# An attention and feed-forward kernel: probabilities times values, and three output blocks, in another order

## The chip, the cores and the metric

The kernel runs as one program on the eight cores of a Trainium2 chip. Each core computes half the rows of one batch entry; the cores exchange nothing. The time is that of the slowest core in microseconds of the device, the median of several executions. A core's engines are TensorE (PE; PEld is its weight load), VectorE (DVE), ScalarE (ACT), GpSimd (POOL) and SyncE (SP); each has its own queue of instructions, which it works off in order, and they wait for each other by semaphores. DMAs are issued from SP, ACT and POOL and move data on 16 DMA engines that the core's queues share.

## The reference

```python
xn = _layernorm(x, axis=-1)                        # x: 4 x 2048 x 4096
c_q = xn @ w_q_down                                # 1536 wide
q_nope, q_rope = c_q @ w_q_up_nope, c_q @ w_q_up_rope   # 32 heads of 128 and 64
c_kv, k_rope = xn @ w_kv_down, xn @ w_k_rope       # 512 and 64 wide, the same for all heads
q_rope, k_rope = _apply_rope(q_rope, ...), _apply_rope(k_rope, ...)
scores = (q_nope . w_uk) . c_kv + q_rope . k_rope  # / sqrt(192), causal
probs = softmax(scores)
out = (probs . c_kv) . w_uv                        # per head; heads side by side, 4096 wide
s = out @ w_out
w = qweight * scales + scaled_zeros                # 4096 x 4096, scales per 128 columns
g = _silu(xn @ w.T + bias)
x = x + s * g
```

This is the reference in short form: its einsums are written as products here, and only what is computed is kept.

## The kernel before

A core has 1024 rows of its own, in 8 tiles of 128, and all 2048 keys. It works in stages: normalise and transpose the rows and make the latents `c_kvT`; make `c_qT`; attention, head after head; then, for eight blocks of 512 output columns, the product with `w_out` (L1196) and that with the dequantised `w` (L1216), which are multiplied and added to x.

Attention is written out by hand as one order for each engine, and the change is in these orders. For each head h:

- TensorE projects the **next** head's queries (`queries_first`, `queries_second`: 12 products each), its keys (`keys`: 4 times 4 products) and, for two heads at a time, the rotary queries (`queries_rotary`, 12 products for each head). It projects a quarter of the values of the next four heads (`values_next`: 4 times 4). All of these pass through the banks `ps_p` (two, used in turn) and `ps_q`, and ACT copies them out; `p_cp` counts the copies of `ps_p`.
- `scores(h, k)` for the 12 segments of `SEG`: a tile of 128 rows against up to 1024 keys. Tiles 0 to 3 are one segment, tiles 4 to 7 two (diagonal part, then the first 1024 keys). There are two score buffers `ps_s`, so score k waits for exponential k - 2 (`e_done`).
- DVE masks and takes the minimum of the negated scores (`maximum`, L961 to L971), ACT the exponential (`exponentials`, L1083) into `P[i]`, DVE divides by the sum (`normalise`). SP then transposes `P[i]` by DMA into `PT0` (tiles 0 to 3) and `PT1` (tiles 4 to 7): 12 DMAs a head. `pt_ld[i]` tells of their landing, and the next head's exponential into `P[i]` waits for it too.
- `product_first` (L839: 8 products of `PT0` with the values) and `product_second` (L852: 16 of `PT1`, in two halves of 8) make the head's output in the one bank `ps_o`. ACT copies it to `o_sb` (`keep_product`), and POOL stores it to `oT_scr` (`store`, L707). In the text, **the late product** is `product_second` of the head before.
- POOL's queue holds, for each head: the two stores, then two or three blocks of `wout_c`, rewritten as bf16 into `wo_scr` (L720), and in every even head the weights of the pair after next (`load_pair`, L693 to L697), in every fourth head those of the values (`load_quad`, L701). It works through them in this order, each store waiting for its copy (`o_cp`).

Where the orders stood: product_second of head h - 1 came behind scores 5 and 6 of head h, product_first of head h behind score 9, and the values' projections behind scores 7, 8, 10 and 11.

At the end POOL loads three blocks of `wo_scr` into `wo_r` and ACT, already behind head 30, the outputs of heads 0 to 15 into `oT[0]` and `oT[1]`. `after_attention` waits for all 64 stores; behind it stand the loads of the other heads' outputs and of the normalised rows `xnT` (both on ACT's queue, L637 and L642), the first rows of x (L1231), and the transposes of the dequantised weights on SP.

## Time and profile before

| | us |
|---|---|
| median of 3 runs | 2659.4 (2649.35 to 2668.53) |
| the profiled execution | 2654.69 |
| its slowest core (core 1), span | 2653.1 |
| the other cores' spans | 2595.3 to 2652.0 |
| TensorE busy (matmuls) | 2175.4, 82% |
| DVE busy | 1307.1, 49% |
| ACT busy | 788.0, 30% |

All rows are of core 1. Times in a timeline count from the start of the span. Attention runs from 488.5 (first exponential) to 1680.5 us (end of the last). The page's PEclk and the windows' PEclk are the share of TensorE's full clock that was granted, on average over the stretch; at any moment it is 1.00 (2.4 GHz) or 0.50 (1.2 GHz). "DMA share" is the mean busy share of the 16 DMA engines. In a timeline the bracket gives the engine's idle time ahead of an instruction and what ended it; matmuls overlap, so a group's length is more than its number times the time from one to the next. SPq and ACTq are instructions by which these engines issue DMAs: their length is the time for which the engine is held.

### The profile page before, as it was taken

Reading aid. Unit: us, or ns where it says so; the run is one execution under the profiler, and the core shown is the slowest. Engines: PE = TensorE matmul, PEld = TensorE weight load, DVE = VectorE, ACT = ScalarE, POOL = GpSimd, SP = SyncE. Lnnn points to the kernel's source line nnn. Section 1 sums busy time; section 2 is a strip of 40 time slices with the busy share of each in tenths; the row PEclk is TensorE's granted clock in tenths of the full one; section 3 lists DMA queues with packets and bytes.
Section 4 is the critical chain, followed back from the end, with each engine's and each line's share of the span. In section 5 each row is a group of like instructions: output and inputs, shape, how many; then the busy total and the mean of one; then the engine's idle time right before and its main releaser. Section 6 shows DMA issues by size and latency. Waiting matters only on the chain.

```text
span 2653.1 us, 34240 instructions; the slowest of 8 cores (2595.3 to 2653.1 us)
## 1 busy us (share of the span) xinstructions
PE 2175.4 (82%) x10880; PEld 1050.9 (40%) x10880; DVE 1307.1 (49%) x3270; ACT 788.0 (30%) x1512; POOL 143.7 (5%) x270
## 2 busy tenths in 40 slices
PE   1878999877776787677777785789999899999996
PEld 1666644333332333333333332334444344444442
DVE  3554100666664766666666685333344343444443
ACT  3454100544443554444445554100010000000100
POOL 0000010000000000000000000000000000000000
PEclk9988999988888988888889997899999999999998
DMA  9436743377787777787788768897986979797695
GB/s 218 162 136 193 167 82 57 51 121 119 129 113 118 120 103 130 126 120 124 122 135 127 132 119 177 220 287 139 208 196 153 196 161 201 153 220 172 165 199 122
DMA packets 519343, 397.78 MB, mean 150 GB/s; under 512 B 455040, under 2 KB 458240, under 8 KB 505856
## 3 DMA queue, kind: packets, MB, share of 16 engines
q1 hardware_dynamic: 464688, 220.33, 41.6%
q0 software_dynamic: 24992, 120.60, 25.1%
q10 hardware_dynamic: 29488, 54.67, 8.0%
q8 instruction: 91, 1.49, 0.3%
q14 instruction: 84, 0.69, 0.1%
HBM read 331.52 MB, written 67.11 MB: 150 GB/s over the span
## 4 chain that ended last, share of the span: by engine, by line
PE 51%; SPq 13%; DMA 13%; DVE 12%; issue 5%; ACT 3%; ACTq 3%; DVEq 0%; POOLq 0%
PE ps_c L1216 16%; SPq L1164 13%; PE ps_c L1196 10%; PE ps_cq L594 6%; DMA PT<-P 5%; PE ps_o L852 5%; PE ps_kv L536 4%; DMA wo_r<-wo_scr 4%; DVE m_part L961 3%; PE ps_p L804 2%; DVE m_diag L971 2%; PE ps_s L821 2%; PE ps_s L825 2%; DMA x_t<-x_own 2%; PE ps_q L747 2%
## 5 line engine op out<-in xcount | busy, mean ns | idle before, releaser
L1196 PE MATMUL ps_c<-wo_r,oT 128*128 128x512 bf16 x2048 | 454.1, 384 | 24.8 <-DMA wo_r<-wo_scr 21.4
L1216 PE MATMUL ps_c<-wg_r,xnT 128*128 128x512 bf16 x2048 | 445.3, 380 | 11.5 <-ACT s_keep L1253 9.1
L661 DVE TENSOR_SCALAR w_nat<-q_st,sz_sb 128x128 bf16<-128x128 int32 x1024 | 267.4, 339 | 221.7 <-DMA wg_r<-w_nat 221.6
L852 PE MATMUL ps_o<-PT,vq 128*128 128x512 bf16 (+3 forms) x512 | 139.7, 431 | 260.3 <-DMA PT<-P 260.2
L1083 ACT ACTIVATE P<-ps_s,m_diag 128x256 bf16<-128x256 f32 (+3 forms) x256 | 203.6, 795 | 439.6 <-DVE m_diag L971 435.0
L1196 PEld LDWEIGHTS ps_c<-wo_r,oT 128*128 128x128 bf16 x2048 | 201.6, 99 | 277.0 <-issue 44.5
L1216 PEld LDWEIGHTS ps_c<-wg_r,xnT 128*128 128x128 bf16 x2048 | 200.3, 98 | 256.5 <-issue 17.9
L968 DVE TENSOR_TENSOR ps_s<-ps_s,mask_s 128x256 f32<-128x256 f32 x256 | 109.7, 428 | 286.5 <-PE ps_s L825 286.1
L821 PE MATMUL ps_s<-kn,qn 128*128 128x512 bf16 (+1 forms) x640 | 192.0, 365 | 52.0 <-ACT P L1083 51.8
L971 DVE TENSOR_REDUCE m_diag<-ps_s 128x1 f32<-128x256 f32 (+3 forms) x256 | 211.2, 825 | 28.2 <-DVE ps_s L968 2.3
L1083 ACT ACTIVATE P<-ps_s,m_all 128x1024 bf16<-128x1024 f32 x128 | 142.7, 1115 | 182.4 <-DVE m_all L965 182.4
L825 PE MATMUL ps_s<-kr,qr 128*128 128x512 bf16 (+1 forms) x640 | 191.9, 365 | 0.0
L852 PEld LDWEIGHTS ps_o<-PT,vq 128*128 128x128 bf16 x512 | 54.7, 116 | 337.9 <-issue 321.6
L594 PE MATMUL ps_cq<-xnT_own,wqd_cb 128*128 128x512 bf16 x768 | 165.9, 379 | 0.0
L1259 ACT ACTIVATE g_t<-ps_c 128x512 f32<-128x512 f32 x64 | 38.2, 597 | 428.5 <-DVE ps_c L1279 428.5
L961 DVE TENSOR_REDUCE m_part<-ps_s 128x1 f32<-128x1024 f32 x128 | 156.0, 1219 | 19.3 <-PE ps_s L825 18.4
L1290 DVE TENSOR_TENSOR x_t<-s_keep,x_t 128x512 f32<-128x512 f32 x64 | 43.4, 689 | 232.9 <-DMA x_t<-x_own 232.9
L1253 ACT COPY s_keep<-ps_c 128x512 f32<-128x512 f32 x64 | 35.5, 601 | 374.8 <-PE ps_c L1196 317.8
L794 PE MATMUL ps_p<-c_kvT,wkv_bf 128*128 128x512 bf16 x512 | 131.4, 379 | 0.1
L804 PE MATMUL ps_p<-wkv_bf,c_kvT 128*128 128x512 bf16 x512 | 130.1, 379 | 0.0
L821 PEld LDWEIGHTS ps_s<-kn,qn 128*128 128x128 bf16 x640 | 61.1, 99 | 152.6 <-issue 105.7
L594 PEld LDWEIGHTS ps_cq<-xnT_own,wqd_cb 128*128 128x128 bf16 x768 | 75.1, 98 | 90.4
(87 smaller groups left out, 2207.2 us busy)
## 6 DMA issues: line engine op xcount, KB each, us to landing
q_st<-q_c SPq DMA_DIRECT2D x62, 1024.0 KB, 7.0
xa<-x_full SPq DMA_DIRECT2D x16, 2048.0 KB, 10.1
...
```

Of the source, the lines that this page charges most:

```text
L594: mm = pe.matmul(ps_cq[m % 2 * 2 + t][:], wqd_cb[m % 5][:, K * 128:(K + 1) * 128], xnT_own[:, K * NT + t * 512:K * NT + t * 512 + 512], st ...
L661: op = ve.tensor_scalar(out=w_nat[b % 2][:, w:w + 128], in0=q_st[b % 2][:, w:w + 128], scalar1=sz_sb[oc % 2][:, col:col + 1], scalar2=sz_s ...
L804: mm = pe.matmul(ps_p[u % 2][:], c_kvT[:, K * SEQ + c * 128:K * SEQ + c * 128 + 128], wuvT_bf[q % 2][:, K * 512:K * 512 + 512], start=(K = ...
L821: pe.matmul(ps_s[n % 2][:, c:c + cw], qn[h % 2][:, i * 128:i * 128 + 128], kn[h % 2][:, k0 + c:k0 + c + cw], start=True, stop=False)
L825: mm = pe.matmul(ps_s[n % 2][:, c:c + cw], qr[h // 2 % 2][:, i * 128:i * 128 + 128], kr[h % 2][:, k0 + c:k0 + c + cw], start=False, stop=True)
L852: mm = pe.matmul(ps_o[:, a:512], vq[h // 4 % 2][:, v0:v0 + 128], PT1[h % 2][:, c * 512 + a:c * 512 + 512], start=(c == 0), stop=(c == 9))
L961: ve.tensor_reduce(m_part[:, c:c + 1], ps_s[n % 2][:], axis=AX.X, op=ALU.min).then_inc(m_red, 1)
L971: ve.tensor_reduce(m_diag[:, c:c + 1], ps_s[n % 2][:, 0:w], axis=AX.X, op=ALU.min).then_inc(m_rdy, 1)
L1083: ac.activation(P[i][:, k0:k0 + w], ps_s[n % 2][:, 0:w], AF.Exp, bias=m[:, c:c + 1], scale=-1.0, accum_out=e_sum[:, c:c + 1]).then_inc(e_d ...
L1164: sp.dma_start_transpose(out=PT_q[:, 0:8, :], in_=Pj[:, 0:1024]).then_inc(pt_ld[i], 16)
L1196: mm = pe.matmul(ps_c[rt][:], oT[K // 8][:, r0:r0 + 128], wo_r[b % 3][:, k * 512:k * 512 + 512], start=(K == 0), stop=(K == 31))
L1216: mm = pe.matmul(ps_c[rt][:], xnT[K // 8][:, r0:r0 + 128], wg_r[b % 3][:, k * 512:k * 512 + 512], start=(K == 0), stop=(K == 31))
```

## The change

For each head h, TensorE now does, between its scores: the rotary queries (behind scores 0 and 1), product_first of head h - 1 (behind score 2), keys, queries, and only behind scores 8 and 9 the two halves of product_second of head h - 1; the values' four projections come last. ACT's copies, DVE's rotary work and POOL's stores follow that order: POOL now stores both halves of head h - 1 in head h, and none in head 0. The buffers of `ps_p` are used in another sequence (keys 0 first, then the queries). At the end, the products of the first three blocks of `w_out` with rows 0 to 6 of 8 (84 matmuls, `project_first`) stand ahead of both products of head 31; `ps_c[7]` is the bank of `ps_o`, so row 7 follows behind the last copy. The loop of the next stage starts with the fourth block.

```diff
--- before.py
+++ after.py
@@ -713,8 +713,8 @@
             load_quad(1)
             for h in range(H):
                 if h >= 1:
+                    store(h - 1, 0)
                     store(h - 1, 1)
-                store(h, 0)
                 if h < 30:
                     for b in range(64 * h // 30, 64 * (h + 1) // 30):
                         gp.dma_start(out=wo_scr[b // 8, b % 8], in_=wout_c[b // 8, b % 8]).then_inc(wc_st, 16)
@@ -733,6 +733,7 @@
                     gp.wait_ge(wc_st, 16 * 64)
                     for b in range(3):
                         load_out_weights(gp, b)
+            store(H - 1, 0)
             store(H - 1, 1)
         @blk.tensor
@@ -879,53 +880,72 @@
                 pe.wait_ge(p_cp, keys_kept(h))
                 pe.wait_ge(qr_done, 2 * (h // 2) + 2)
                 scores(h, 0)
+                if rope:
+                    queries_rotary(p, t, 0, 6)
+                scores(h, 1)
+                if rope:
+                    queries_rotary(p, t, 6, 12)
+                scores(h, 2)
+                if h >= 1:
+                    product_first(h - 1)
                 if nxt:
-                    queries_first(h + 1, u, 0, 6)
-                scores(h, 1)
-                if nxt:
-                    queries_first(h + 1, u, 6, 12)
-                scores(h, 2)
-                if nxt:
-                    keys(h + 1, u + 1, 0)
-                if rope:
-                    queries_rotary(p, t, 0, 4)
+                    keys(h + 1, u, 0)
                 scores(h, 3)
                 if nxt:
-                    keys(h + 1, u + 2, 1)
-                if rope:
-                    queries_rotary(p, t, 4, 8)
+                    queries_first(h + 1, u + 1, 0, 6)
                 pe.wait_ge(q1_cp, h + 1)
                 scores(h, 4)
                 if nxt:
+                    queries_first(h + 1, u + 1, 6, 12)
+                scores(h, 5)
+                if nxt:
+                    keys(h + 1, u + 2, 1)
+                    queries_second(h + 1, 0, 4)
+                scores(h, 6)
+                if nxt:
                     keys(h + 1, u + 3, 2)
-                if rope:
-                    queries_rotary(p, t, 8, 12)
-                scores(h, 5)
+                    queries_second(h + 1, 4, 8)
+                scores(h, 7)
+                if nxt:
+                    keys(h + 1, u + 4, 3)
+                    queries_second(h + 1, 8, 12)
+                scores(h, 8)
                 if h >= 1:
                     product_second(h - 1, (0, 1, 2, 3, 4, 5, 6, 7))
-                scores(h, 6)
+                scores(h, 9)
                 if h >= 1:
                     product_second(h - 1, (10, 11, 12, 13, 14, 15, 8, 9))
-                if nxt:
-                    keys(h + 1, u + 4, 3)
-                scores(h, 7)
+                scores(h, 10)
                 values_next(h, 0)
-                if nxt:
-                    queries_second(h + 1, 0, 4)
-                scores(h, 8)
                 values_next(h, 1)
-                if nxt:
-                    queries_second(h + 1, 4, 8)
-                scores(h, 9)
-                product_first(h)
-                scores(h, 10)
+                scores(h, 11)
                 values_next(h, 2)
-                if nxt:
-                    queries_second(h + 1, 8, 12)
-                scores(h, 11)
                 values_next(h, 3)
+
+
+
+            def project_first(rt, b):
+                for k in range(4):
+                    K = b * 4 + k
+                    r0 = K % 8 * NT + rt * 128
+                    mm = pe.matmul(ps_c[rt][:], oT[K // 8][:, r0:r0 + 128],
+                                   wo_r[b][:, k * 512:k * 512 + 512], start=(K == 0), stop=False)
+                return mm
+
+            pe.wait_ge(e_done, 12 * H)
+            pe.wait_ge(p_cp, keys_kept(H - 1))
+            pe.wait_ge(q1_cp, H)
+            for b in range(3):
+                pe.wait_ge(or_ld[b // 2], 16)
+                pe.wait_ge(wo_ld[b], 16)
+                for rt in range(7):
+                    project_first(rt, b)
+            product_first(H - 1)
             product_second(H - 1, (0, 1, 2, 3, 4, 5, 6, 7))
             product_second(H - 1, (10, 11, 12, 13, 14, 15, 8, 9))
+            pe.wait_ge(o_cp, 2 * H)
+            for b in range(3):
+                project_first(7, b).then_inc(wo_used, 1)
         @blk.vector
         def _(ve):
@@ -1012,21 +1032,21 @@
                 maximum(h, 1)
                 normalise(h, 0)
                 maximum(h, 2)
+                if rope:
+                    rotate_products(h + 2, 0)
                 normalise(h, 1)
                 maximum(h, 3)
+                if rope:
+                    rotate_products(h + 2, 1)
                 normalise(h, 2)
                 maximum(h, 4)
                 normalise(h, 3)
+                if rope:
+                    rotate_sum(h + 2)
                 maximum(h, 5)
-                if rope:
-                    rotate_products(h + 2, 0)
                 maximum(h, 6)
                 normalise(h, 4)
-                if rope:
-                    rotate_products(h + 2, 1)
                 maximum(h, 7)
-                if rope:
-                    rotate_sum(h + 2)
                 maximum(h, 8)
                 normalise(h, 5)
                 maximum(h, 9)
@@ -1103,34 +1123,34 @@
                 u = first_kept(h)
                 exponentials(h, 0)
                 exponentials(h, 1)
+                exponentials(h, 2)
+                if h >= 1:
+                    keep_product(h - 1, 0)
                 if nxt:
-                    keep_queries_first(h + 1, u)
-                exponentials(h, 2)
+                    keep_keys(h + 1, u, 0)
+                exponentials(h, 3)
+                exponentials(h, 4)
                 if nxt:
-                    keep_keys(h + 1, u + 1, 0)
-                exponentials(h, 3)
+                    keep_queries_first(h + 1, u + 1)
+                exponentials(h, 5)
                 if nxt:
                     keep_keys(h + 1, u + 2, 1)
-                exponentials(h, 4)
+                exponentials(h, 6)
                 if nxt:
                     keep_keys(h + 1, u + 3, 2)
-                exponentials(h, 5)
-                exponentials(h, 6)
+                exponentials(h, 7)
+                if nxt:
+                    keep_keys(h + 1, u + 4, 3)
+                    keep_queries_second(h + 1)
+                exponentials(h, 8)
+                exponentials(h, 9)
                 if h >= 1:
                     keep_product(h - 1, 1)
-                if nxt:
-                    keep_keys(h + 1, u + 4, 3)
-                exponentials(h, 7)
+                exponentials(h, 10)
                 keep_values_next(h, 0)
-                exponentials(h, 8)
                 keep_values_next(h, 1)
-                exponentials(h, 9)
-                keep_product(h, 0)
-                exponentials(h, 10)
+                exponentials(h, 11)
                 keep_values_next(h, 2)
-                if nxt:
-                    keep_queries_second(h + 1)
-                exponentials(h, 11)
                 keep_values_next(h, 3)
                 if h == H - 2:
                     after_projections(ac)
@@ -1141,6 +1161,7 @@
                         ac.wait_ge(o_st[g], 16 * 16)
                     load_heads(ac, 0)
                     load_heads(ac, 1)
+            keep_product(H - 1, 0)
             keep_product(H - 1, 1)
         @blk.sync
@@ -1175,19 +1196,13 @@
         @blk.tensor
         def _(pe):
-
-            pe.wait_ge(e_done, 12 * H)
-            pe.wait_ge(p_cp, keys_kept(H - 1))
-            pe.wait_ge(q1_cp, H)
             for oc in range(8):
-                for kb in range(8):
+                for kb in range(3 if oc == 0 else 0, 8):
                     b = oc * 8 + kb
-                    if oc == 0 and kb % 2 == 0:
+                    if oc == 0:
                         pe.wait_ge(or_ld[kb // 2], 16)
                     pe.wait_ge(wo_ld[b % 3], 16 * (b // 3 + 1))
                     for rt in range(8):
-                        if b == 0 and rt == 7:
-                            pe.wait_ge(o_cp, 2 * H)
                         if kb == 0 and oc >= 1:
                             pe.wait_ge(g_silu, 8 * (oc - 1) + rt + 1)
                         for k in range(4):
```

TensorE in the middle of an even head (`PT_1` and `PT_0` are buffers of the two parities of heads; L821 and L825 are one score, L852 the late product, L804 values). Before, from score 5 on, L794 the keys:

```order
L821 MATMUL ps_s<-kn,qn 128x512 x2
L825 MATMUL ps_s<-kr,qr 128x512 x2
L852 MATMUL ps_o<-PT_1,vq 128x512 x8
L821 MATMUL ps_s<-kn,qn 128x512
L825 MATMUL ps_s<-kr,qr 128x512
L852 MATMUL ps_o<-PT_1,vq 128x384 x2
L852 MATMUL ps_o<-PT_1,vq 128x256 x2
L852 MATMUL ps_o<-PT_1,vq 128x128 x2
L852 MATMUL ps_o<-PT_1,vq 128x512 x2
L794 MATMUL ps_p<-c_kvT,wkv_bf 128x512 x4
L821 MATMUL ps_s<-kn,qn 128x512 x2
L825 MATMUL ps_s<-kr,qr 128x512 x2
```

And now, from behind score 8 on (L822 and L826 are one score, L853 the late product, L805 values):

```order
L853 MATMUL ps_o<-PT_1,vq 128x512 x8
L822 MATMUL ps_s<-kn,qn 128x512 x2
L826 MATMUL ps_s<-kr,qr 128x512 x2
L853 MATMUL ps_o<-PT_1,vq 128x384 x2
L853 MATMUL ps_o<-PT_1,vq 128x256 x2
L853 MATMUL ps_o<-PT_1,vq 128x128 x2
L853 MATMUL ps_o<-PT_1,vq 128x512 x2
L822 MATMUL ps_s<-kn,qn 128x512 x2
L826 MATMUL ps_s<-kr,qr 128x512 x2
L805 MATMUL ps_p<-wkv_bf,c_kvT 128x512 x8
L822 MATMUL ps_s<-kn,qn 128x512 x2
L826 MATMUL ps_s<-kr,qr 128x512 x2
```

The late product's two halves moved from behind scores 5 and 6 to behind scores 8 and 9, and the values' projections (two at a time, x8) to behind scores 10 and 11.

TensorE, the end of attention. Before:

```order
L852 MATMUL ps_o<-PT_1,vq 128x512 x8
L852 MATMUL ps_o<-PT_1,vq 128x384 x2
L852 MATMUL ps_o<-PT_1,vq 128x256 x2
L852 MATMUL ps_o<-PT_1,vq 128x128 x2
L852 MATMUL ps_o<-PT_1,vq 128x512 x2
L1176 UNCONDITIONAL_BRANCH
L1196 MATMUL ps_c<-wo_r,oT 128x512 x256
```

And now (L931 is `project_first`, L840 product_first):

```order
L931 MATMUL ps_c<-wo_r,oT 128x512 x84
L840 MATMUL ps_o<-PT_1,vq 128x512
L840 MATMUL ps_o<-PT_1,vq 128x384 x2
L840 MATMUL ps_o<-PT_1,vq 128x256 x2
L840 MATMUL ps_o<-PT_1,vq 128x128 x2
L840 MATMUL ps_o<-PT_1,vq 128x512
L853 MATMUL ps_o<-PT_1,vq 128x512 x8
L853 MATMUL ps_o<-PT_1,vq 128x384 x2
L853 MATMUL ps_o<-PT_1,vq 128x256 x2
L853 MATMUL ps_o<-PT_1,vq 128x128 x2
L853 MATMUL ps_o<-PT_1,vq 128x512 x2
L931 MATMUL ps_c<-wo_r,oT 128x512 x12
```

84 of the first 256 products of the stage moved ahead of the last 24 of attention (product_first and product_second of head 31); 12 stand behind them, and 160 are left for the stage's loop.

ACT, the end of a head, from its last diagonal exponential. Before:

```order
L1083 ACTIVATE P,e_diag<-ps_s,m_diag 128x1024
L1059 CAST vq<-ps_p 128x512
L1050 CAST qn<-ps_q 128x512
L1083 ACTIVATE P,e_rest<-ps_s,m_all 128x1024
L1087 ACTIVATE f_diag<-m_diag,m_all 128x1
L1059 CAST vq<-ps_p 128x512
L1083 ACTIVATE P,e_diag<-ps_s,m_diag 128x256
```

And now, from the copy of the late product on:

```order
L1103 ACTIVATE P,e_diag<-ps_s,m_diag 128x1024
L1079 CAST vq<-ps_p 128x512 x2
L1103 ACTIVATE P,e_rest<-ps_s,m_all 128x1024
L1107 ACTIVATE f_diag<-m_diag,m_all 128x1
L1079 CAST vq<-ps_p 128x512 x2
L1103 ACTIVATE P,e_diag<-ps_s,m_diag 128x256
```

The queries' copy (L1050) has gone ahead, and two casts of values each stand behind the last two tiles' exponentials.

## Rows read from the trace of the kernel before

**Rows 1.** The page, first row.

```profile
span 2653.1 us, 34240 instructions; the slowest of 8 cores (2595.3 to 2653.1 us)
```

**Rows 2.** Waits, all of the span: us in total, times, longest us.

```profile
PE ps_o L852 <- DMA PT<-P: 260.2, 31, 17.0
```

**Rows 3.** Windows: heads 1, 2, 3, 15, 26, 27, 29, 31; heads 1 to 29.

```profile
core 1: us, PE busy (x) PEld busy (x) DVE busy (x) ACT busy (x) POOL busy (x), PEclk, DMA share, GB/s
517.40:563.70 46.30, 28.70 (x133) 12.65 (x132) 24.36 (x57) 18.14 (x41) 2.11 (x4) 0.82 0.81 122
563.70:594.10 30.40, 26.93 (x134) 12.33 (x132) 24.49 (x57) 18.17 (x41) 3.77 (x7) 1.00 0.77 125
594.10:637.80 43.70, 29.69 (x135) 13.26 (x133) 24.58 (x57) 18.28 (x42) 2.24 (x4) 0.84 0.71 118
1061.00:1106.40 45.40, 28.57 (x133) 12.79 (x132) 24.43 (x56) 18.10 (x41) 2.10 (x4) 0.81 0.77 125
1471.60:1500.40 28.80, 27.01 (x133) 12.33 (x132) 24.35 (x56) 18.09 (x41) 3.78 (x7) 1.00 0.75 129
1500.40:1542.60 42.20, 29.45 (x134) 13.09 (x133) 24.55 (x57) 18.22 (x42) 2.11 (x4) 0.84 0.71 122
1572.00:1600.80 28.80, 23.88 (x116) 10.72 (x116) 24.40 (x56) 16.15 (x37) 2.79 (x5) 1.00 0.72 129
1638.20:1680.20 42.00, 17.26 (x60) 6.45 (x60) 18.90 (x43) 13.21 (x30) 2.67 (x5) 0.70 0.78 200
517.40:1600.80 1083.40, 815.04 (x3795) 365.26 (x3793) 709.46 (x1624) 523.03 (x1153) 88.97 (x164) 0.89 0.77 122
```

**Rows 4.** Timeline of TensorE, head 15: start us, length us, instruction, idle time before it.

```profile
1069.62 0.59 PE L825 MATMUL ps_s<-kr,qr 128*128 128x512 bf16 x2
1086.03 3.57 PE L852 MATMUL ps_o<-PT,vq 128*128 128x512 bf16 x8 [15.81 <-DMA PT<-P]
```

**Rows 5.** Timeline of SP, end of head 14 and head 15 (start, length).

```profile
1061.97 20.53 SPq L1164 DMA_TRANSPOSE PT<-P  x1
...
1083.98 5.06 SPq L1161 DMA_TRANSPOSE PT<-P  x4
```

**Rows 6.** Timeline of GpSimd (POOL), end of head 14.

```profile
1057.13 1.50 POOL L720 DMA_DIRECT2D wo_scr<-wout_c  x3
```

**Rows 7.** DMA, 1056 to 1084 us: queue share; issues, median us to landing.

```profile
q0 software_dynamic: 576, 3.15, 75.8%
...
PT<-P SPq DMA_TRANSPOSE x5, 22.5
```

**Rows 8.** DMA issues, all of the span.

```profile
PT<-P SPq DMA_TRANSPOSE x384, 3.2
```

**Rows 9.** Timeline of DVE and ACT, head 15.

```profile
1098.34 1.22 DVE L961 TENSOR_REDUCE m_part<-ps_s 128x1 f32<-128x1024 f32 x1
...
1099.98 1.11 ACT L1083 ACTIVATE P<-ps_s,m_all 128x1024 bf16<-128x1024 f32 x1 [1.31 <-DVE m_all L965]
...
1102.91 0.58 ACT L1059 CAST vq<-ps_p 128x512 bf16<-128x512 f32 x1
```

**Rows 10.** Timeline, end of attention and start of the next stage.

```profile
1680.18 0.28 ACT L1087 ACTIVATE f_diag<-m_diag,m_all 128x1 f32<-128x1 f32 x1
...
1687.16 4.49 PE L852 MATMUL ps_o<-PT,vq 128*128 128x512 bf16 x16 [12.06 <-DMA PT<-P]
...
1691.49 55.42 PE L1196 MATMUL ps_c<-wo_r,oT 128*128 128x512 bf16 x256
...
1695.01 1.01 ACTq L637 DMA_DIRECT2D oT<-oT_scr  x2
...
1696.05 38.35 ACTq L642 DMA_DIRECT2D xnT<-xn_scr  x4
...
1734.43 18.02 ACTq L1231 DMA_DIRECT2D x_t<-x_own  x3
...
1754.56 57.36 PE L1216 MATMUL ps_c<-wg_r,xnT 128*128 128x512 bf16 x256 [7.65 <-ACT s_keep L1253]
```

## Prediction

> **What bounds the kernel now.** I read the page first, then the table of waits. The profiled execution took 2654.7 us, its slowest core spans 2653.1 us [rows 1]; that is 4.7 us below the median of 2659.4 us. The costliest idle time of TensorE is the wait of L852 for the transposes `PT<-P`: 260.2 us in 31 waits, one in each head of attention but the first [rows 2].
>
> Next the heads one by one, each counted from its first exponential to that of the next head [rows 3]. They alternate. Even heads 2 to 26 (13 of them, 30.4 the first, 28.8 the last) have a mean of 31.4 us, odd heads 3 to 27 (13, 43.7 and 42.2) one of 43.9. DVE is busy 24.4 us in every head, TensorE 27 to 29.7, and head 29, with 3 us less for TensorE, still takes 28.8: a head that waits for nothing is paced by the chain of scores, maximum and exponential, and 28.8 us is its floor. An odd head has 15 us on top, the wait at L852 and some time at the lower clock after it (granted 0.81 in head 15, 1.00 in even heads).
>
> Head 15, from 1061.0, shows where the wait comes from. TensorE was done with its scores at 1070.2 and started the late product at 1086.0 [rows 4]. The transposes of the last tiles of head 14 had been issued up to 1062, but SP sat 20.5 us in one issue, and only after it, at 1084, came those of head 15 at 1.25 us each [rows 5]. GpSimd had begun at 1057.1 to issue its loads [rows 6]: three blocks of output weights and, in even heads alone, the next pair's weights. In the 28 us from 1056 their queue has 75.8% of all sixteen DMA engines, and the transposes beside them land 22.5 us after issue [rows 7] where the median of all is 3.2 [rows 8]. So **the late product can't start before about 25 us into an odd head**, whatever else TensorE does.
>
> **What moves, and its price.** (1) The late product stood behind score 5 and stands behind score 8 now. TensorE has 0.216 us for a unit of 512 columns (256 in 55.4 us [rows 10]). Ahead of the late product there were 15 units of scores and 36 of projections; now 24 of scores and 57 of projections and of the other product: 81 units, 17.5 us. The release stays at 25 us, as GpSimd still issues the loads behind the copy of the late product, at the end of an even head. TensorE then waits some 8 us where it waited 15.8. After the release, head 15 had 20.4 us left [rows 3, 4]. What is left now: the first half of the product, 3.4 us (8 of 512 columns took 3.57 behind the wait [rows 4], twice 0.216 each, 1.2 instead of 2.4 GHz); score 9, 1.1; its minimum and m_all, 1.5; its exponential, 1.2 [rows 9]; score 10 lies beside these, its maximum is 1.7 and its exponential 1.2; score 11 beside these again, minimum and exponential 3.0; the next head's first score, maximum and start of its exponential, 1.3. That is 14.4 us instead of 20.4: 6.0 us in each of 13 odd heads, **78 us**. The ends are 12.9 us (the product at full clock), 98, and 16 us (two more latencies in series), 57. I take 14.4 because the product behind the wait has been seen at the low rate.
>
> The page "TensorE: Matmul & The Clock Gate" of the Trainium skill (section "Why this matters for your kernels") warns that an idle TensorE comes back at the lower clock. By that rule, with which rows 4 agree, the shortened wait still pays it; without it the sum would be 20 us better.
>
> (2) Even heads are 2.6 us above the floor, held by the same transposes behind the odd head's smaller batch, which has output weights and no pair in it. Reached at 17.5 us instead of 11, the late product finds them landed. Against this, the values' four projections now end the head, and the last two wait for casts on ACT (0.58 us [rows 9]) that stand behind exponential 10; this puts the next head's first score about 1 us later. I take 30.0 us, nearest to the floor's rows: 13 x 1.4 = **18 us**. The ends are 28.8 us (34) and 31.4 (nothing). Heads 0, 28 and 29 have nothing to give back and get 0.5 us dearer each: **-1.5**.
>
> (3) The rotary products and sum, 2.8 us of DVE, move from maxima 5 to 8 to maxima 2 to 4. In an odd head part of them lay inside the wait. They still have cover there, since DVE now has the 8 us ahead of the late product; in an even head the sum on the engine is the same. I cost it at nothing; without the cover it is 1 us a head.
>
> (4) Head 1 took 46.3 us [rows 3]. In head 0 GpSimd has no store to wait for any more, so its loads start some 10 us earlier, when head 1's queries and keys are done, and land by 15 us into head 1, ahead of 17.5. It then takes 30 us: **16**; if they start as late as before, 6.
>
> (5) Head 31 (42.0 us [rows 3]) loses the same stretch behind its wait as the odd heads and has no successor's work: 7. Head 30 gets 3. Together **10**; from 5 to 14.
>
> (6) The end. Three blocks (84 products, 18.2 us, 20 with a start at the lower clock) now run between the last exponential (its tail ends at 1680.5) and the products of head 31. Before, TensorE idled there to 1687.2, did 4.5 us of products, and with copy and store landed the next stage's loads started at 1695.0 [rows 10], 14.5 us behind the exponential. Now: 20 + 5.2 for both products with the copy between + 3.5 for the last copy and store = 28.7, so the loads start **14 us later**. Does that matter? ACT is held from 1696.0 to 1752.5 in issuing L642 and L1231, and L1216 has to wait for its first copy: it starts at 1754.6, 59.6 us after the loads, though TensorE was done at 1746.9 [rows 10]. The loads set that time, and they lose no byte. The 96 early products save TensorE 20.8 us that it then spends waiting. Ends: 8 us, if the DMA engines make up some of it, and 20, if the output weights' fourth block, now issued 8 us behind its use, is waited for too.
>
> Sum: 78 + 18 - 1.5 + 16 + 10 - 14 = 106.5 us. 2654.7 - 106.5 = 2548.2, and with the 4.7 us between profiled run and median **2553 us**. The stages before and after stay as they are.
>
> **Rivals.**
> A. The DMA engines become the pace. Over heads 1 to 29 they are busy 77% [rows 3], 58 us of each pair's 75.3; my pair of 67.9 asks for 85%. If the loads stretch, or an odd head's own transposes, begun only behind the release, run into its own batch and hold up the even head, half of the 96 us of (1) and (2) goes: 2601 us. Against it stands that the even head now grants its product 6 us more.
>
> B. Slower: SP's serial queue is the pace. A pair of 75.3 us is 20.5 blocked, 24 issues x 1.25 = 30 [rows 5], and 25 of waiting for normalised tiles or behind the odd head's batch. If those 25 stay, the pair stays, and what the change adds decides: 14 at the end and 1 us in 28 heads for the values, less 16 for head 1: 2659.4 + 26 = 2685 us. It decides once these waits stay above 23 us a pair. Against it: an odd head's tiles 4 and 5 are now normalised ahead of the release, and no longer behind it.
>
> C. The transposes get through beside the loads once heads are shorter. If the release falls below 17.5 us, an odd head takes 30.5: 13 x 5.9 more, 2476 us. Rows 7 speak against it.
> The page "DMA: Bandwidth & Descriptors" of the Trainium skill (section "Queues, rings and completion order") says that an engine takes turns between queue rows packet by packet, which is this rival's mechanism; the landing after 22.5 us shows no fair share of time for the transposes.
>
> **Chances.** The forecast 0.62, A 0.20, B 0.13, C 0.05. Within 1% of the median (2633 to 2686, about what a measurement tells from no change) lie A's poor end and a little of B: 0.07. Slower by over 1%: 0.11, the rest of B, which with dearer values passes its 2685. Faster: 0.82. The ends above give the forecast's own range, 2515 to 2595. The stated range reaches through A and leaves out B and C: 2510 to 2635.
>
> **What the profile will show.** Right, if the wait for `PT<-P` at the late product (L853 there) falls from 260 us to between 100 and 140, with odd heads of 36 to 39 us and even ones near 30; if loads issued at the end of an even head still hold the transposes until 22 to 25 us into the next; and if the next stage's loads start 28 to 30 us behind the last exponential, with the first product with `wg_r` some 60 us behind them. Wrong, if odd heads stay above 42 us (B); if even heads grow waits for `PT<-P`, or exponentials wait for P tiles that aren't transposed yet (A); if the odd head's wait is gone (C); or if the first product with `wg_r` isn't some 14 us later, counted from the last exponential, than before.

## The result, and the profile after

The changed kernel took 2514.5 us (median of 4 runs, 2502.8 to 2520.6) against 2654.4 (4 runs) of the kernel before: 139.9 us less by the medians. The ratio estimated from all these runs is 0.950, with a 95% interval of 0.944 to 0.957. The forecast was 2553. Some executions run slower as a whole, at a lower granted clock on one die or both; the medians and ratios here leave them out. The profiled execution took 2510.8 us:

```profile
span 2509.2 us, 34062 instructions; the slowest of 8 cores (2462.4 to 2509.2 us)
```

Against [rows 1] this is 143.9 us less, from core 1 there to core 0 here; both are the slowest cores of their runs. The table of waits (engine, line and what it waited for: us in total, times, longest us), against [rows 2]:

```profile
PE ps_s L822 <- ACT P L1103: 79.2, 75, 3.8
...
PE ps_o L853 <- DMA PT<-P: 72.3, 15, 8.7
...
PE ps_p L805 <- ACT vq L1079: 34.9, 28, 1.3
...
ACT P L1103 <- DMA PT<-P: 14.1, 8, 3.8
```

The wait for `PT<-P` went from 260.2 us in 31 waits to 72.3 in 15. The third row is new: 1.3 us in each head for a copy of the values, which step (2) had expected. The fourth is new too. In 7 of the 13 odd heads 3 to 27, and once in head 30, the exponential of tile 6's diagonal part finds its P tile not yet transposed; in head 15 it starts 21.9 us in, 2.3 us ahead of the late product. The windows of heads 1, 2, 3, 15, 26, 27 and 31 and of heads 1 to 29, against [rows 3]:

```profile
core 0: us, PE busy (x) PEld busy (x) DVE busy (x) ACT busy (x) POOL busy (x), PEclk, DMA share, GB/s
517.80:547.90 30.10, 26.76 (x132) 12.57 (x133) 24.42 (x57) 18.18 (x41) 2.24 (x4) 1.00 0.86 140
547.90:577.80 29.90, 26.67 (x131) 12.54 (x133) 24.47 (x57) 18.14 (x41) 3.89 (x7) 1.00 0.96 124
577.80:616.00 38.20, 29.05 (x131) 13.01 (x133) 24.56 (x57) 18.23 (x41) 2.24 (x4) 0.91 0.90 135
980.60:1018.90 38.30, 28.72 (x129) 12.91 (x131) 24.33 (x55) 18.29 (x42) 2.24 (x4) 0.91 0.96 148
1350.20:1379.90 29.70, 26.66 (x131) 12.50 (x133) 24.42 (x57) 18.13 (x41) 3.89 (x7) 1.00 0.77 125
1379.90:1415.20 35.30, 28.52 (x131) 12.88 (x133) 24.51 (x57) 18.12 (x41) 2.24 (x4) 0.95 0.95 146
1512.80:1543.70 30.90, 16.83 (x59) 6.60 (x60) 18.91 (x43) 13.13 (x30) 2.72 (x5) 0.72 0.87 252
517.80:1473.30 955.50, 793.51 (x3716) 364.61 (x3790) 708.86 (x1624) 522.59 (x1154) 91.01 (x164) 0.96 0.88 137
```

Head 1 is 16.2 us shorter, odd heads 3 to 27 have a mean of 36.9 us where it was 43.9, even heads 2 to 26 one of 29.8 (31.4). On each of the eight cores the mean of the even heads is 29.8 us, and none waits for transposes. The granted clock of an odd head rose with the shorter wait, in head 15 from 0.81 to 0.91. The column of the DMA share shows the price of the shorter time: 0.88 over heads 1 to 29 where it was 0.77.

Head 15 in detail, against [rows 4]. TensorE (start, length, instruction, idle time before it and its cause):

```profile
997.82 0.49 PE L826 MATMUL ps_s<-kr,qr 128*128 128x512 bf16 x2
1004.85 3.57 PE L853 MATMUL ps_o<-PT,vq 128*128 128x512 bf16 x8 [6.54 <-DMA PT<-P]
```

then SP, against [rows 5]:

```profile
981.33 19.98 SPq L1185 DMA_TRANSPOSE PT<-P  x1
...
1002.81 5.16 SPq L1182 DMA_TRANSPOSE PT<-P  x4
```

GpSimd, against [rows 6]:

```profile
976.22 1.50 POOL L720 DMA_DIRECT2D wo_scr<-wout_c  x3
```

and the DMA queues and issues (last number: us from issue to landing) from 975 to 1002 us, against [rows 7]:

```profile
q0 software_dynamic: 624, 3.28, 75.1%
...
PT<-P SPq DMA_TRANSPOSE x4, 23.4
```

The picture is that of before, drawn closer. GpSimd issues its batch 4.4 us ahead of the head, SP is held for 20 us in one issue, and the transposes of head 14's last tiles land 23.4 us after issue. The late product starts 24.2 us into the head (980.6), in step (1) 25. Only TensorE arrives later at it, so it waits 6.5 us instead of 15.8. Its first 8 products still take 3.57 us, the lower of the two clocks, behind the shorter wait as behind the longer.

The end of attention, against [rows 10] (SPq, ACTq: an issue of a DMA, its length the time for which the engine is held):

```profile
1543.64 0.28 ACT L1107 ACTIVATE f_diag<-m_diag,m_all 128x1 f32<-128x1 f32 x1
...
1545.46 19.78 PE L931 MATMUL ps_c<-wo_r,oT 128*128 128x512 bf16 x82 [5.61 <-DMA wo_r<-wo_scr]
...
1567.21 2.97 PE L853 MATMUL ps_o<-PT,vq 128*128 128x512 bf16 x16 [0.88 <-ACT o_sb L1090]
...
1573.53 1.01 ACTq L637 DMA_DIRECT2D oT<-oT_scr  x2
...
1574.57 42.06 ACTq L642 DMA_DIRECT2D xnT<-xn_scr  x4
...
1577.57 9.56 PE L1211 MATMUL ps_c<-wo_r,oT 128*128 128x512 bf16 x32 [3.76 <-DMA wo_r<-wo_scr]
...
1616.66 13.67 ACTq L1246 DMA_DIRECT2D x_t<-x_own  x3
...
1632.44 7.92 PE L1231 MATMUL ps_c<-wg_r,xnT 128*128 128x512 bf16 x25 [16.29 <-ACT s_keep L1268]
```

The loads of the next stage start at 1573.5, 29.9 us behind the start of attention's last ACT instruction (14.8 before), and the first product with `wg_r` at 1632.4, 88.8 us behind it (74.4 before). From here on, "behind the last exponential" is counted from that start.

### The profile page after: what moved, and what is told of

Its sections match the earlier page's. It is cut to its first block, busy times and chain, and to the rows that moved or that the text cites. A ratio compares the mean times of both kernels' runs of the same rounds, so it can differ in the third digit from the quotient of the medians.

```text
span 2509.2 us, 34062 instructions; the slowest of 8 cores (2462.4 to 2509.2 us)
## 1 busy us (share of the span) xinstructions
PE 2145.7 (86%) x10698; PEld 1051.4 (42%) x10880; DVE 1306.9 (52%) x3270; ACT 788.8 (31%) x1512; POOL 145.9 (6%) x270
## 4 chain that ended last, share of the span: by engine, by line
PE 54%; DVE 11%; SPq 9%; DMA 9%; issue 9%; ACT 4%; ACTq 3%; DVEq 0%; POOLq 0%; POOL 0%
PE ps_c L1231 17%; PE ps_c L1211 12%; SPq L1185 9%; PE ps_cq L594 7%; PE ps_o L853 4%; DMA wo_r<-wo_scr 4%; PE ps_kv L536 4%; DMA PT<-P 3%; PE ps_p L805 3%; DVE ps_s L988 2%; DMA xa<-x_full 2%; PE ps_s L822 2%; PE ps_s L826 2%; DVE m_diag L991 2%; ACTq L642 2%
## 5 line engine op out<-in xcount | busy, mean ns | idle before, releaser
L1211 PE MATMUL ps_c<-wo_r,oT 128*128 128x512 bf16 x1913 | 424.1, 380 | 21.1 <-DMA wo_r<-wo_scr 14.2
L1211 PEld LDWEIGHTS ps_c<-wo_r,oT 128*128 128x128 bf16 x1952 | 190.4, 98 | 254.8 <-issue 29.6
L822 PE MATMUL ps_s<-kn,qn 128*128 128x256 bf16 (+1 forms) x636 | 193.2, 369 | 79.7 <-ACT P L1103 79.2
L826 PE MATMUL ps_s<-kr,qr 128*128 128x512 bf16 (+1 forms) x626 | 188.8, 366 | 0.5
L853 PE MATMUL ps_o<-PT,vq 128*128 128x512 bf16 (+3 forms) x504 | 122.3, 392 | 73.9 <-DMA PT<-P 72.3
L805 PE MATMUL ps_p<-wkv_bf,c_kvT 128*128 128x512 bf16 x497 | 119.6, 378 | 35.6 <-ACT vq L1079 34.9
L822 PEld LDWEIGHTS ps_s<-kn,qn 128*128 128x128 bf16 x640 | 59.4, 100 | 177.4 <-issue 124.3
L1294 DVE TENSOR_TENSOR ps_c<-ps_c,bias_bc 128x512 f32<-128x512 f32 x64 | 44.5, 695 | 122.7 <-PE ps_c L1231 122.0
```

The source lines that it names most:

```text
L805: mm = pe.matmul(ps_p[u % 2][:], c_kvT[:, K * SEQ + c * 128:K * SEQ + c * 128 + 128], wuvT_bf[q % 2][:, K * 512:K * 512 + 512], start=(K = ...
L822: pe.matmul(ps_s[n % 2][:, c:c + cw], qn[h % 2][:, i * 128:i * 128 + 128], kn[h % 2][:, k0 + c:k0 + c + cw], start=True, stop=False)
L826: mm = pe.matmul(ps_s[n % 2][:, c:c + cw], qr[h // 2 % 2][:, i * 128:i * 128 + 128], kr[h % 2][:, k0 + c:k0 + c + cw], start=False, stop=True)
L853: mm = pe.matmul(ps_o[:, a:512], vq[h // 4 % 2][:, v0:v0 + 128], PT1[h % 2][:, c * 512 + a:c * 512 + 512], start=(c == 0), stop=(c == 9))
L1211: mm = pe.matmul(ps_c[rt][:], oT[K // 8][:, r0:r0 + 128], wo_r[b % 3][:, k * 512:k * 512 + 512], start=(K == 0), stop=(K == 31))
```

## Experiments

Two theories were to be told apart from their rivals. For the heads: an odd head is the landing of the last transposes, which the loads issued behind the even head set, and a fixed rest behind it; the change shortened the rest and left the landing. The rivals are that SP's serial queue sets the landing, whatever is loaded, or that the sixteen DMA engines are simply full. For the end: the next stage's loads set the time of its first `wg_r` product, so the early blocks cost what they put these loads back; the rival is that their work is given back.

All ratios are to the kernel before on the same chip, with their 95% intervals; the change itself stood at 0.950. The kernels ran in three groups, one chip each: the first holds the change again, no early blocks, early blocks alone and one early block; the second the two that concern the pairs' loads (not the one behind tile 7) and the two that move a product; the third the rest and the change again. The change did not run in the second group, so its kernels are compared with 0.945 to 0.950 from elsewhere. From each profiled execution I give means over the eight cores: the length of odd heads 3 to 27 and of even heads 2 to 26; for odd heads the wait at the late product and the **landing** (from the head's first exponential to when the last transposes of the head before had landed); the length of attention; and behind the last exponential the start of the loads, of the first product with `wg_r`, and the end.

| kernel | ratio | odd | wait | landing | even | attention | loads | `wg_r` | end |
|---|---|---|---|---|---|---|---|---|---|
| before | 1 | 42.4 | 12.2 | 21.2 | 31.6 | 1176.1 | 15.8 | 73.5 | 965.1 |
| the change | 0.950 | 35.0 | 3.7 | 21.4 | 29.8 | 1028.4 | 29.9 | 87.7 | 973.9 |
| no early blocks | 0.943 | 35.0 | 3.7 | 21.4 | 29.8 | 1029.6 | 18.0 | 77.2 | 964.0 |
| early blocks alone | 1.012 | 42.2 | 12.1 | 21.1 | 31.3 | 1168.8 | 28.2 | 84.8 | 970.8 |
| one early block | 0.945 | 35.2 | 3.9 | 21.6 | 29.8 | 1033.4 | 18.6 | 77.2 | 962.3 |
| pair loads in odd heads | 0.973 | 39.6 | 8.4 | 24.9 | 29.8 | | | | |
| no pair loads | 0.922 | 29.9 | 0.1 | 13.4 | 29.8 | 963.6 | | | |
| product one score later | 0.959 | 36.2 | 4.0 | 23.8 | 30.5 | | | | |
| first product in own head | 0.958 | 34.8 | 3.3 | 21.1 | 30.4 | | | | |
| output weights earlier | 0.928 | 31.8 | 1.5 | 18.7 | 29.8 | 989.5 | 29.9 | 87.9 | 974.2 |
| both together | 0.925 | 31.6 | 1.3 | 18.3 | 29.8 | 989.8 | 18.6 | 78.0 | 965.5 |

### The change once more

> The changed kernel once more, as the base for the other runs on this chip. Theory: ratio to the kernel before 0.945 to 0.955; in the profile odd heads 3 to 27 of 34 to 37 us on every core, even heads 29.8, the first product with wg_r 85 to 90 us behind the last exponential.

> The changed kernel on the chip of these runs, for the comparison: ratio 0.945 to 0.952, odd heads 34 to 37 us, even 29.8.

0.947 (0.943 to 0.952) on the first group's chip, 0.945 (0.941 to 0.950) on the third's, with odd heads of 34.3 to 35.9 us on the eight cores of the third group's profile. The gain comes out again on both chips, and these are the marks for what ran beside them. The means over the cores repeat closely: in the third group's profile the odd heads are 35.0 us, the `wg_r` product comes at 88.3 and the end at 973.7.

### The end: what the early blocks cost

**No early blocks**, the reordering of the heads alone:

```diff
-            for b in range(3):
-                pe.wait_ge(or_ld[b // 2], 16)
-                pe.wait_ge(wo_ld[b], 16)
-                for rt in range(7):
-                    project_first(rt, b)
             product_first(H - 1)
...
-                for kb in range(3 if oc == 0 else 0, 8):
+                for kb in range(8):
```

> The changed kernel with the end as before: no output block ahead of the last products, all 256 products of the first output block behind them. Theory D (the loads behind after_attention set the start of the products with wg_r): the loads start 15 us behind the last exponential instead of 30, the first product with wg_r at 73 us instead of 88, and the kernel is 8 to 14 us faster than the change, as what was lost there is mostly still lost at the end. Rival E (the early blocks are a gain, since TensorE was idle and has 20.8 us less to do): this run is 5 to 20 us slower than the change. Rival F (the later stage evens it out, because its DMA work and not its start sets the end): no difference within 3 us, though the first product with wg_r comes 14 us earlier.

0.943 (0.938 to 0.948), with 0.947 for the change beside it. The two intervals overlap. The cores' spans separate them more clearly: their mean over the eight cores was 2468.2 to 2478.4 us in the three executions counted here and 2482.7 to 2492.6 in the three of the change on the same chip, 15.2 us apart in the mean. So do the profiles: the heads are the same to the tenth, the loads start 11.9 us earlier behind the last exponential, the first product with `wg_r` 10.5 us and the end 9.9 us. Timeline of its slowest core:

```profile
1541.12 0.28 ACT L1088 ACTIVATE f_diag<-m_diag,m_all 128x1 f32<-128x1 f32 x1
...
1551.19 5.71 PE L853 MATMUL ps_o<-PT,vq 128*128 128x512 bf16 x16 [12.78 <-DMA PT<-P]
...
1560.23 1.02 ACTq L637 DMA_DIRECT2D oT<-oT_scr  x2
...
1620.59 20.57 PE L1218 MATMUL ps_c<-wg_r,xnT 128*128 128x512 bf16 x84 [8.34 <-ACT s_keep L1255]
```

Without the blocks TensorE idles 12.8 us for the transposes of head 31, then makes its products and goes straight on. It does 84 products less ahead of the loads, and the 256 of the first round behind them; still the first product with `wg_r` comes 79.5 us behind the exponential (1541.1), where it was 88.8. In every kernel whose end the table gives it comes 56.6 to 59.4 us behind the start of the loads, early or late. So the loads set the time of that product, and the early blocks only put the loads back. The rival, that their work is given back, falls for this place: the blocks cost the end 10 us. Part of the 14 us by which the loads moved is made up behind them; what makes it up wasn't looked into.

**Early blocks alone**, put into the kernel before:

```diff
                 values_next(h, 3)
+            for b in range(3):
+                pe.wait_ge(or_ld[b // 2], 16)
+                pe.wait_ge(wo_ld[b], 16)
+                for rt in range(7):
+                    project_first(rt, b)
             product_second(H - 1, (0, 1, 2, 3, 4, 5, 6, 7))
```

> The kernel before with the change's end alone: three blocks (84 products) between the last exponential and the second product of head 31, nothing else changed. Theory D: the first product with wg_r 14 us later behind the last exponential than in the kernel before, and the kernel 8 to 14 us slower than it. Rival E: 5 to 20 us faster. Rival F: the same within 3 us.

1.012 (1.007 to 1.016), slower by some 30 us, where 8 to 14 had been expected. The sign is that of the theory and the size is not: in the profile the loads start 12.4 us later, the `wg_r` product 11.3 us and the end 5.7 us, and the heads are those of before. The profiled execution doesn't show 30 us (span 2649.9, before 2653.1) because it was the fastest of its six, 2651.5 us against a median of 2677.6. Over all counted executions on this chip the mean of the eight cores' spans is 2635.1 us against 2617.1, so an average core is 18 us slower and the slowest one 30. Between the 6 us that the profile shows at the end and these 18, the rest stays open.

**One early block**, the other two behind the last products, so that only 28 products stand ahead of them:

```diff
-            for b in range(3):
-                pe.wait_ge(or_ld[b // 2], 16)
-                pe.wait_ge(wo_ld[b], 16)
-                for rt in range(7):
-                    project_first(rt, b)
+            pe.wait_ge(or_ld[0], 16)
+            pe.wait_ge(wo_ld[0], 16)
+            for rt in range(7):
+                project_first(rt, 0)
             product_first(H - 1)
```

> The change with one block (28 products, 6.1 us) ahead of the last products of head 31 instead of three; blocks two and three follow behind them. That fills only the time in which the transposes of head 31 are under way. Theory D: the loads start 17 to 19 us behind the last exponential, the first product with wg_r at 75 to 78 us, and the kernel gets 7 to 11 us back of what the three blocks cost. Rival E: 5 to 13 us slower than the change. Rival F: the same within 3 us.

0.945 (0.942 to 0.948), which doesn't part from the 0.947 of the change beside it. By the mean of the cores' spans it lies 9.0 us below the change (2478.7 and 2487.7), within the 7 to 11 us expected. In the profile the loads start at 18.6 us and the end is at 962.3, no later than without any block. By the profile one block fits into the time in which head 31's transposes land; three do not.

### The heads: what sets the release

**No pair loads.** This kernel leaves out the loads of the queries' and keys' weights behind the first two pairs and uses those of heads 0 to 3 for all heads, and the batch behind an even head holds output weights only. Its output is not that of the reference:

```diff
-                if h % 2 == 0 and p + 2 < 16:
+                if False:
```

> The change without the loads of the pairs' weights behind the first two pairs (heads 4 to 31 use stale weights of queries, keys and rotary queries; values' weights and output weights are loaded as ever). It takes the suspected cause away and with it 20 of the 58 us of DMA work of a pair. Theory L: no odd head waits at the late product any more, all heads 29 to 31 us, attention near 32 x 30 = 960 us and the kernel 55 to 75 us faster than the change (ratio 0.92 to 0.93). Rival S (the wait is SP's serial issuing of 12 transposes a head, not the loads): odd heads keep more than half of their wait of 3 to 5 us, and the ratio stays above 0.94.

0.922 (0.918 to 0.927). Odd heads take 29.9 us, as even ones, and the transposes land after 13.4 us instead of 21.4. Windows of heads 14 and 15 on its slowest core:

```profile
core 0: us, PE busy (x) PEld busy (x) DVE busy (x) ACT busy (x) POOL busy (x), PEclk, DMA share, GB/s
903.30:933.20 29.90, 27.03 (x135) 12.64 (x133) 24.46 (x57) 18.00 (x41) 2.75 (x5) 1.00 0.72 124
933.20:962.60 29.40, 26.54 (x133) 12.35 (x131) 24.16 (x56) 18.15 (x41) 2.27 (x4) 1.00 0.96 144
```

Head 15 took 38.3 us in the change and takes 29.4 here, at the full clock. So the pair's loads in front of it are what keeps the transposes, and not SP's queue of issues as such: SP issues the same 12 transposes a head. This run takes bytes away as well, so by itself it doesn't tell whether the engines were full or the transposes stood behind one batch; the runs that move loads without changing their bytes do.

**Pair loads in odd heads.** If the release hangs on the loads, issue them when nobody needs the transposes: between the two stores of an odd head, 7 us in, where I took the previous head's transposes to be through.

```diff
                     store(h - 1, 0)
-                    store(h - 1, 1)
...
-                if h % 2 == 0 and p + 2 < 16:
+                if h % 2 == 1 and p + 2 < 16:
...
                     load_pair(p + 2)
+                if h >= 1:
+                    store(h - 1, 1)
```

> The change, with GpSimd issuing the next pair's weights in the odd head, behind its first store (some 6 us in), instead of at the end of the even head; the output weights stay where they are. Theory L (an odd head is the landing of the load batch plus a fixed 13.7 us): the batch at the end of an even head is now output weights alone, its transposes land some 8 to 12 us into the odd head, ahead of the late product at 17.5, so odd heads fall from 35 to 30 to 31 us and the kernel by 40 to 65 us, to a ratio of 0.925 to 0.935 to the kernel before. Rival P (the DMA engines or SP's queue are by now the pace of a pair, 58 us of DMA work and 30 us of issues): the wait moves to the even head, which grows from 29.8 by what the odd one loses, a pair stays at 64 to 66 us, and the ratio at 0.945 to 0.95.

0.973 (0.965 to 0.981), worse than the change, and the forecast missed. Head 15 (from 994.7) on its slowest core, GpSimd, SP and TensorE in turn:

```profile
990.35 1.49 POOL L727 DMA_DIRECT2D wo_scr<-wout_c  x3
...
1001.88 0.54 POOL L693 DMA_DIRECT2D wkv_bf<-wqun_t  x1 [0.33 <-issue]
```

```profile
995.46 19.79 SPq L1186 DMA_TRANSPOSE PT<-P  x1
1015.35 6.83 SPq L1189 DMA_TRANSPOSE PT<-P  x1
```

```profile
1026.78 3.19 PE L854 MATMUL ps_o<-PT,vq 128*128 128x512 bf16 x8 [14.33 <-DMA PT<-P]
```

The output weights, issued 4.4 us ahead of the head, were still running and SP was sitting in one issue when the pair's loads joined them at 1001.9. SP came out of it at 1015.3, and the product started 32.1 us into the head behind a wait of 14.3. The two batches had become one long one. In the means the landing rose from 21.4 to 24.9, and where an odd head waited, in 80 of 104, the rest of the head behind the landing was 13.7 us (13.6 in the change). With the same bytes a pair of heads takes 69.4 us where it took 64.8, so the amount of DMA work alone doesn't set the pair's time. What was wrong in my expectation was when the transposes are through, not what holds them.

**Pair loads behind tile 7**: the same move, but GpSimd first waits until the transposes of the last tile have landed, so the batch of an odd head can't meet them.

```diff
+                if h % 2 == 1 and p + 2 < 16:
+                    gp.wait_ge(pt_ld[7], 32 * h)
```

> The change, with the next pair's weights issued in the odd head as in the run before that did so, but only once the last tile's transposes of the even head have landed (GpSimd waits for pt_ld[7]). That run grew the odd heads because the pair's loads joined the output weights of the even head before tile 7 was through. Theory L: tile 7 now lands 8 to 13 us into the odd head, no odd head waits at the late product, and it takes 30 us. The pair's loads then hold the odd head's own transposes to some 26 us, and its output weights follow at once, so the even head's late product finds tile 7 only at 18 to 24 us: even heads 30 to 36. A pair is 60 to 66 us against 64.7, the kernel between 30 us faster and 15 us slower than the change (ratio 0.937 to 0.953). Rival P (the DMA engines' work is the pace of a pair): a pair stays at 64 to 66 us, the wait has only moved, ratio 0.945 to 0.953. The two part at a pair of 63 us.

0.937 (0.928 to 0.945), with a wide interval. Its profiled execution took 2581.5 us where the three that are counted took 2478.2 to 2509.4, at a mean granted clock of 0.92 to 0.93 where the change had 0.96 to 0.97. Cores 2, 3, 6 and 7 started attention at the usual time, 484 to 487 us, and I read those. Odd heads have means of 29.9 to 30.2 us with waits at the late product of at most 0.4, but even ones of 32.2 to 35.5, and a pair takes 62.1 to 65.4 us, 64.8 in the change. On core 3 the time lies in single even heads, 10, 16 and 18 with 46 to 53 us beside others of 30. What they wait for is not the late product. Core 3's table of waits (L842 is product_first, L784 the queries):

```profile
ACT P L1105 <- DMA PT<-P: 28.2, 5, 13.0
PE ps_o L842 <- DMA PT<-P: 25.8, 4, 12.1
PE ps_q L784 <- DMA wkv_bf<-wqur_t: 14.2, 5, 6.7
```

In the even heads 2 to 26 of the change none of the three is there. Here exponentials wait until a P tile of the odd head is transposed, product_first waits for tiles 0 to 3, and the queries wait for the pair's own weights, which now arrive too late. So the wait was moved to other places and only in part removed. In the executions that are counted the kernel gains more than this profile shows: the mean of the cores' spans is 2458.5 us, 32.6 below the change on the same chip. If all of it lies in the 13 pairs, that is 2.5 us each, a pair of some 62.3 us by this estimate. That is just under the 63 at which theory and rival part, too close to decide.

**Output weights earlier**: eight of the 64 blocks are rewritten in the stage that makes `c_qT` and eight ahead of head 0, so that the batch ahead of an odd head has one block beside the pair's weights, and that ahead of an even head two blocks.

```diff
+                if m >= 4:
+                    b = m - 4
+                    gp.dma_start(out=wo_scr[b // 8, b % 8], in_=wout_c[b // 8, b % 8]).then_inc(wc_st, 16)
...
+            for b in range(8, 16):
+                gp.dma_start(out=wo_scr[b // 8, b % 8], in_=wout_c[b // 8, b % 8]).then_inc(wc_st, 16)
...
-                    for b in range(64 * h // 30, 64 * (h + 1) // 30):
+                    n = {28: 3, 29: 4}.get(h, 1 + h % 2)
```

> The change, with 8 of the 64 blocks of output weights rewritten during the projection of c_q (one behind each of the loads 4 to 11 of that stage) and 8 more behind the first loads of attention; head 1 to 27 then have 1 block in even and 2 in odd heads, heads 28 and 29 have 3 and 4. The same bytes are moved, only earlier. Theory L: the batch of an even head is one to two blocks (6 to 8 us) shorter, tile 7 lands 14 to 16 us into the odd head instead of 21.8, ahead of the late product at 17.5; odd heads fall from 35 to 30 to 31 us, the kernel gets 45 to 65 us faster than the change, ratio 0.923 to 0.933. The c_q stage stays as it is, as its DMA engines are idle half of the time. Rival P: a pair's transposes and what is left of the loads (52 us) hold the pair above 63 us, ratio above 0.94. Rival Q: the early blocks delay the c_q stage's own weights, so that attention starts over 10 us later and half of the gain is lost.

0.928 (0.923 to 0.933), as expected; that run too has fewer bytes to load in attention. The total of the wait at the late product (there L861) on its slowest core, and its heads 14 and 15:

```profile
PE ps_o L861 <- DMA PT<-P: 24.0, 11, 5.4
```

```profile
core 4: us, PE busy (x) PEld busy (x) DVE busy (x) ACT busy (x) POOL busy (x), PEclk, DMA share, GB/s
915.30:945.30 30.00, 27.13 (x135) 12.65 (x134) 24.55 (x58) 18.11 (x42) 3.41 (x6) 1.00 0.81 130
945.30:976.60 31.30, 26.68 (x132) 12.32 (x131) 24.27 (x56) 18.13 (x41) 2.25 (x4) 1.00 1.08 148
```

72.3 us have become 24.0; in the means over the cores odd heads take 31.8 us, even ones 29.8. The landing came to 18.7 us, just behind the 17.5 us of work ahead of the product. Attention starts at 482 to 489 us in the span as before, so the blocks in the earlier stage cost nothing there.

**The late product one score later**, if the landing can't move: behind scores 9 and 10.

```diff
                 scores(h, 8)
+                scores(h, 9)
                 if h >= 1:
                     product_second(h - 1, (0, 1, 2, 3, 4, 5, 6, 7))
-                scores(h, 9)
+                scores(h, 10)
```

> The change with the halves of the late product behind scores 9 and 10 instead of 8 and 9 (and its copy behind exponential 10). Theory L: the landing stays, some 21 to 22 us into an odd head; the product is reached 1 to 2 us later and less of the head is left behind it, so the 13.7 us shrink to 11 to 12: an odd head 1.5 to 2.5 us shorter, ratio 0.935 to 0.945 (7 to 14 us below what two more odd microseconds each give). Even heads 29.8 to 30.3. Rival B (TensorE's work at the end of the head is the bound behind the release: 24 units of product and values, so moving scores ahead changes nothing): odd heads unchanged at 35, or even heads longer by over 1 us as the casts at the head's end come later, ratio 0.947 or above.

0.959 (0.951 to 0.967), a miss: the expectation had been a gain. The rest behind the landing, where a head waited, fell as expected, from 13.6 to 12.4 us, but the landing rose from 21.4 to 23.8, and in even heads from 11.3 to 14.1. GpSimd issues its batch behind the store of the late product; a product that comes later puts the batch back, and with it the end of the batch in the next head. In the means of heads 3 to 27 the batch is issued 2.9 us ahead of an odd head instead of 4.1, and its last load lands 20.2 us into it instead of 16.0. The later issue accounts for 1.2 of these 4.2 us; why the batch itself also takes 3 us longer stays open. The even heads, which had nothing to gain, pay 0.6 us each. The order of TensorE sets the time of the loads as well as meeting it.

**The first product in its own head**, as it stood before the change (behind score 11), with everything else as in the change:

```diff
                 scores(h, 2)
-                if h >= 1:
-                    product_first(h - 1)
...
                 scores(h, 11)
+                product_first(h)
                 values_next(h, 2)
```

> The change with product_first of head h back in its own head (behind score 11 of head h, with its copy and store there) instead of behind score 2 of head h + 1. Theory L: in an odd head the transposes of tiles 0 to 3 are issued only when the batch has landed and land 25 to 30 us in; product_first now comes about 31 to 34 us into it, so it just finds them there: odd heads at most 1 us longer. Its 5 units and its copy now stand at the crowded end of each head, ahead of the last values: all heads 0.5 to 1.5 us longer, ratio 0.953 to 0.965. Rival G (the move of product_first was half of the gain, because ps_o and its copies tie the two products): over 2 us a head, ratio above 0.97. Rival N (no price at all): ratio within 0.003 of the change's.

0.958 (0.949 to 0.966), in the range expected. Odd heads are 0.1 us shorter and even ones 0.5 us longer; head 1 takes 31.4 us instead of 30.1, and attention 1036.9 instead of 1028.4. So the move of the first product to the next head brings the smaller part, 8.5 us of the 148 that attention lost in the means over the cores. The larger part came with the late product and the projections that went ahead of it; these two were not separated.

**Both together**: output weights earlier and one early block.

> The run with earlier output weights and, at the end of attention, one block ahead of the last products instead of three. Theory D and L together: another 6 to 11 us below that run, ratio 0.920 to 0.930. Rival F (the later stage evens out its start): within 3 us of it.

2457.6 us, 0.925 (0.921 to 0.930), where the change on the same chip had 0.945. In the profile the two gains add: the heads are those of output weights earlier, the end is 8.4 us nearer to the last exponential than in the change. The times don't show it as clearly. 0.925 doesn't part from the 0.928 of output weights earlier, and the mean of the cores' spans is 3.9 us lower (2440.0 and 2443.9), where 6 to 11 had been expected. This version beats both kernels.

## Why the prediction was right or wrong

The profiled execution was 143.9 us shorter, where the sum said 106.5. The 37 us between them are 15 in attention, 21 behind it, and 1 ahead of it. The median was 2514.5 where the forecast said 2553.

That compares core 1 of one execution with core 0 of another, and some of the 21 us is chance of which core was slowest. In the means over the eight cores the span fell by 141.3 us: attention by 147.7 and what stands ahead of it by 2.4, while the end grew by 8.7. So of the 35 us that the sum lacks by this measure, 27 lie in attention, where it had 120.5. The odd heads alone gave 97 us for 78 and the even ones 23 for 18.

**Step (1), the odd heads: the mechanism held, the size was off.** 91 us (13 x 7.0) instead of 78. The transposes land as late as before (21.2 and 21.4 us into the head, in the means over the cores), so my "the release stays" was right, and of head 15, which I had worked it out on, every part fits: release at 24.2 instead of 25, 14.1 us behind it instead of 14.4. The term that was mis-sized is the 20.4 us for what was left behind the release before: it is head 15's. On the slowest core the mean landing is 22.5 us before and 22.8 after, and 22.5 + 21.4 = 43.9 is the mean odd head before, 22.8 + 14.2 = 36.9 (rounded) the one after. So the rest behind the landing fell from 21.4 by 7.2 us and not from 20.4 by 6.0. Head 15's release of 25 us is late as well. With it the wait was put at 8 us in each head, 100 to 140 us in total, and that failed: it is 72.3. In the means over all cores an odd head takes 35.0 us, below the 36 to 39 that were forecast. The kernel without pair loads shows what this step rests on, odd heads of 29.9 us once the batch is small.

**Step (2), the even heads: right.** 21 us instead of 18, with 29.8 us for 30.0. **Step (3)**: even heads at 29.8 us on every core, 1 us above the floor of head 29, leave no room for a cost of the rotary work above what step (2) took; it wasn't measured by itself. Heads 0, 28 and 29 together cost 1.2 us (1.5), but all of it lies in head 0, 30.4 us for 28.9. **Step (4), head 1: right**, 30.1 us and 16.2 saved.

**Step (5), heads 30 and 31: right in the sum, not in its parts.** 9 us instead of 10 on the slowest cores, but head 31 gave 11.1 instead of 7 and head 30 lost 2.1 instead of giving 3. In the means over the cores the parts fit, 3.8 (39.5 to 35.7) and 7.3 (39.4 to 32.1). Head 30 ranges from 35.1 to 44.6 us on the cores of before, and from 32.3 to 39.5 on those of the change.

**Step (6), the end: the start was right, what it costs at the end was not.** Counted from the end of the last exponential, as the forecast did, the loads start 28.7 us behind it by the forecast and 29.6 by the trace; the `wg_r` product comes 14.4 us later by the slowest cores and 14.2 by the means, 14 by the forecast. But I let these 14 us run through to the end unabridged. The end is 8.8 us later behind the last exponential in the means over the cores, and on the slowest cores 7.3 us earlier (972.9 and 965.6). So in the means some 60% of the delay arrives. In this stage the end behind the last exponential ranges from 950.0 to 972.9 us on the cores of before and from 965.6 to 984.7 on those of the change, which is more than the term. The slowest core of before happens to have the longest end of its eight, and that of the change the shortest. A single core's end can't bear such a term; the difference between my 14 and the slowest cores' -7 is the 21 of the 37 us. Against the kernel without early blocks the term is 10 us by the means.

**The rivals.** A (the DMA engines as the pace) would have shown in even heads that wait for transposes, and they wait nowhere, at a DMA share of 0.88. Against the engines as the pace speak also the 69.4 and 66.6 us a pair in the kernels that moved loads or the product with the same bytes. Its other sign, exponentials that wait for P tiles that aren't transposed yet, did appear, small: 14.1 us in 8 waits, none before. In heads 2 to 27 they stand in odd heads alone, ahead of the late product's own wait for the same late transposes, and no even head waits; they grow large only with the pair loads behind tile 7. B (SP's queue) falls by the odd heads themselves, which became shorter by 7 us; with the pair's loads gone SP issues the same transposes in heads of 29.9 us. C (transposes share the engines once heads are shorter) falls: the landing did not move. (Its price was off too: the sum's own odd head, 43.9 - 6.0 = 37.9 us, less 30.5 is 7.4 us a head and not 5.9.) The page "DMA: Bandwidth & Descriptors" of the Trainium skill, section "Queues, rings and completion order", has an engine take turns between queue rows packet by packet; as before, the landing after 23.4 us shows no fair share of time for the transposes.

On the clock, the first 8 products of the late product took 3.57 us again behind a wait of 6.5 us, at a granted clock of 0.50. With this the rule of the Trainium skill, page "TensorE: Matmul & The Clock Gate", section "Why this matters for your kernels", that an idle TensorE comes back at the lower clock, agrees again.
